# A selective scan beside a mixture of experts: loads reordered and brought forward, backward chunks gated in reverse, result stored by chunks

**Trace summary.** The page is one execution under the profiler, slowest core; times in us unless marked ns, Lnnn a source line. Parts: engine busy times, 40 slices in busy tenths (PEclk is TensorE's granted clock), DMA queues, the critical chain, the costliest instruction groups (busy, mean ns, idle before and its releaser), DMA issues. The chain is left out here.

```text
span 1492.8 us, 18241 instructions
## 1 busy us (share of the span) xinstructions
PE 994.9 (67%) x5865; PEld 327.3 (22%) x5865; DVE 1241.4 (83%) x1874; ACT 865.8 (58%) x1286; POOL 514.5 (34%) x472
## 2 busy tenths in 40 slices
PE   1439997888888888888888886243275555542444
PEld 0124331111111111111111112021043333310111
DVE  7975466899999999999999932899996666798996
ACT  3134557677777777777777786243454444553441
POOL 2311021300000000000000000698995666799894
PEclk7769996899999999999999998555566767675555
DMA  3004242300000000000000003764857675795530
GB/s 88 0 3 159 107 171 107 105 13 1 1 26 26 1 1 7 21 25 2 1 1 2 1 1 73 165 134 102 199 122 172 143 171 139 169 188 112 113 85 29
DMA packets 88785, 111.42 MB, mean 75 GB/s; under 512 B 15539, under 2 KB 46042, under 8 KB 88690
## 3 DMA queue, kind: packets, MB, share of 16 engines
q1 hardware_dynamic: 87666, 108.16, 29.1%
q0 software_dynamic: 1024, 2.10, 0.5%
HBM read 84.36 MB, written 25.56 MB: 74 GB/s over the span
## 5 line engine op out<-in xcount | busy, mean ns | idle before, releaser
L768 DVE TENSOR_REDUCE at_mpart<-psum 128x1 f32<-128x512 f32 x1024 | 637.8, 683 | 52.5 <-PE psum L915 49.2
L744 ACT ACTIVATE at_probs<-psum 128x1024 f32<-128x1024 f32 x512 | 495.2, 1021 | 147.3 <-PE psum L943 147.0
L1276 POOL TENSOR_TENSOR t_inject<-t_dus,t_bs 128x512 f32<-128x512 f32 x256 | 320.1, 1276 | 93.3 <-issue 38.9
L1642 PE MATMUL psum<-t_hc,stack 128*32 128x512 f32 x512 | 108.2, 930 | 254.5 <-DVE t_hc L1454 254.3
L956 PE MATMUL psum<-at_probs,at_vg 128*32 128x512 f32 x2048 | 274.7, 608 | 0.5 <-ACT at_probs L744 0.4
L915 PE MATMUL psum<-at_ks,at_qs 56*128 56x512 bf16 x1024 | 203.1, 393 | 94.0 <-DVE at_mpart L768 93.3
L1334 ACT ACTIVATE psum<-t_dts,aneg 128x512 f32<-128x512 f32 x256 | 175.9, 692 | 83.5 <-DVE t_hc L1454 39.3
L640 POOL CAST at_m<-at_mneg 128x16 bf16<-128x16 f32 x16 | 3.1, 196 | 584.3 <-DVE at_mneg L773 572.7
L1531 DVE TENSOR_TENSOR_SCAN psum<-psum,t_last,t_inject 128x512 f32<-128x512 f32 x142 | 178.8, 1277 | 11.9 <-issue 9.5
L943 PE MATMUL psum<-at_qs,at_ks 59*128 59x512 bf16 x1024 | 157.8, 380 | 9.7 <-ACT at_probs L744 8.2
L915 PEld LDWEIGHTS psum<-at_ks,at_qs 56*128 56x128 bf16 x1024 | 49.3, 93 | 424.2 <-DVE at_mpart L768 408.5
(11 more groups left out here) (241 smaller groups left out, 956.8 us busy)
## 6 DMA issues: line engine op xcount, KB each, us to landing
t_dts<-mp_dt_d SPq DMA_DIRECT2D x64, 256.0 KB, 6.1
t_dus<-mp_dtu_d SPq DMA_DIRECT2D x64, 256.0 KB
t_w<-in_w SPq DMA_DIRECT2D x46, 256.0 KB
t_bs<-mp_bc_d SPq DMA_DIRECT2D x128, 64.0 KB
t_cs<-mp_bc_d SPq DMA_DIRECT2D x128, 64.0 KB
mp_u_d<-mp_u SPq DMA_DIRECT2D x8, 512.0 KB, 5.1
mp_z_d<-mp_z SPq DMA_DIRECT2D x8, 512.0 KB, 4.9
mp_dt_d<-mp_soft_dt SPq DMA_DIRECT2D x8, 512.0 KB, 2.9
```

Of the source, the lines that this page charges most:

```text
L744: act.activation(probs[:, u_ % 2, p, :], s_pair[p], ACT.Exp, scale=float(HD) ** -0.5).then_inc(probs_ready, 1)
L768: dve.reduce_max(mpart[:, s % 2, 2 * jp + b, i, kc:kc + 1], ring[x % 3], AX.X).then_inc(ring_free, 1)
L1276: pool.tensor_tensor(inject[:, k % NI, :], dus[:, i % 2, j, :], bs[:, m % NBC, :], ALU.mult).then_inc(injected, 1)
L1642: mm = pe.matmul(y_bank[GC * j:GC * (j + 1), :], S.stack[:, :], hc[:, r % 2, j, :], start=False, stop=(q == NQ - 1), tile_position=(0, GC ...
```

**Starting point.**

- time, median of 3: 1499.34 us
- profiled execution: 1494.55 us, span 1492.8 us
- VectorE busy: 1241.4 us (83%)
- PE busy: 994.9 us (67%)
- ScalarE busy: 865.8 us (58%)
- GpSimd busy: 514.5 us (34%)
- DMA: 111.42 MB, mean 75 GB/s
- tail stage: from about 918 us to the end

**Task.**

```python
xn = _layernorm(x)
x = x + _L1_attn_ref(xn, ...) + _L1_ffn_ref(xn, ...)

# _L1_attn_ref: a selective scan (256 channels, 16 states) forward and on the flipped tokens
h = jnp.exp(dt_t[..., None] * A) * h + (dt_t * u_t)[..., None] * B_t[:, None, :]
y_t = jnp.einsum('bdn,bn->bd', h, C_t)
y = (ys + u * Dp) * _silu(z)                  # then y @ Wout.T
x + y_fwd + jnp.flip(y_bwd, axis=1)

# _L1_ffn_ref: attention with 16 heads, then one of 8 experts for each token
x = x + (o @ wo + bo)
hn2 = _layernorm(x, ln2_g, ln2_b)
idx = jnp.argmax(hn2 @ gate_w + gate_b, axis=-1)
mid = jax.nn.relu(hn2 @ w1[e] + b1[e]); y = mid @ w2[e] + b2[e]     # e = idx of the token
x + moe
```

**Patch.** In the tail the loads are split into four kinds (steps, u and z, B and C, experts) that SyncE issues in another order. The inputs of the first two blocks and the first five rows of B and C are loaded by the front stage after its fifth attention step, into a buffer that the stages share; waits on them leave the tail. The attention's projection, normalisation, routing, and the expert slots are placed some rounds later. Backward chunks are written into `gated` in reverse order of tokens, so that the copy to `nat` and the product with the flip matrix go. The result is stored in four parts by the tail, three of them while it still runs. The rows of `at_v` are laid out so that TensorE reads them without the copy to `oin`.

```diff
 # front stage, SyncE, loop over the attention steps s
+                if s == NCH:
+                    for st in (u_st, z_st, bc_st, dt_st, dtu_st):
+                        for done in st:
+                            sp.wait_ge(done, 16 * NN // len(st))
+                    for i in range(2):
+                        first.load_steps(S, sp, i, first_in[i], 0)
+                        first.load_steps(S, sp, i, first_in[2 + i], 1)
+                        first.load_uz(S, sp, i, first_in[4 + i])
+                    for m in range(Inputs.NBC):
+                        first.load_bc(S, sp, m, first_in[6 + m])
...
 # tail stage
-        FIRST_SLOT = 17
-        GATHER = 46
-        SCATTER = 10
+        FIRST_SLOT = 20
+        GATHER = 49
+        SCATTER = 13
...
+            def load_steps(i):
+                sp.wait_ge(decay_ready, PB * (i - 1))
+                feed.load_steps(S, sp, i, dt_in[i % 2], 0)
+                sp.wait_ge(injected, PB * (i - 1))
+                feed.load_steps(S, sp, i, du_in[i % 2], 1)
+
+            def load_uz(i):
+                sp.wait_ge(y_free, i - 1)
+                feed.load_uz(S, sp, i, uz_in[i % 2])
...
+            def store_out(c):
+                sp.wait_ge(emptied["dve"], EMPTIED[USE["O", NN - 1 - c]][1])
+                sp.wait_ge(res_c, NCH + c + 1)
+                part = slice(TPC * c, TPC * (c + 1))
+                sp.dma_start(natural(out)[:, part, :], S.res[:, part, :]).then_inc(stored, 16)
...
-            load_block(0)
-            for q in range(NQ):
-                load_bc(0, q)
...
             for r in range(NR):
-                if (n := chunk_at(r, -4)) is not None:
-                    load_block(NB * n)
-                if (n := chunk_at(r, 1)) is not None:
-                    load_block(NB * n + 1)
-                for q in range(NQ):
-                    if (n := chunk_at(r, q - 4)) is not None:
-                        load_bc(n, q)
+                i, rest = divmod(r, NQ)
+                if rest == 0 and 2 <= i + 1 < NN * NB:
+                    load_steps(i + 1)
+                if NBC <= r // 8 * NQ + NQ + r % 8 - 4 < NN * NQ and r % 8 >= 4:
+                    load_bc(r // 8 * NQ + r % 8)
+                if (s := slot_at(r, -2)) is not None:
+                    load_expert(s)
+                if rest == 1 and 2 <= i + 1 < NN * NB:
+                    load_uz(i + 1)
                 if r == SCATTER + 4:
                     for n in range(NX):
                         load_rows(n)
-                if (s := slot_at(r, -4)) is not None:
-                    load_expert(s)
                 if (s := slot_at(r, 4)) is not None:
                     store_result(s)
...
+                if GATHER + 9 <= r < GATHER + 11:
+                    store_out(NCH - 1 - (r - GATHER - 9))
+                if r == 61:
+                    store_out(1)
+            store_out(0)
+            sp.wait_ge(stored, 16 * NCH)
...
 # VectorE, gate(i)
-                dve.tensor_tensor(gated[:, n % 2, b, :], uz[:, i % 2, 1, :], y_bank, ALU.mult).then_inc(y_free, 1)
+                in_order = gated[:, n % 2, b, :] if n < NCH else gated[:, n % 2, b, ::-1]
+                dve.tensor_tensor(in_order, uz[:, i % 2, 1, :], y_bank, ALU.mult).then_inc(y_free, 1)
...
 # VectorE, loop over the steps k
                 if 2 <= k < 2 + NCH:
-                    attended_out(k - 2)
-                    standardize(k - 2)
-                if k == 24:
+                    attention_sums(k - 2)
+                if k == 6:
+                    variances()
+                if 9 <= k < 9 + NCH:
+                    attended_out(k - 9)
+                    standardize(k - 9)
+                if k == 14:
+                    numbers()
+                if k == 36:
                     for c in range(NCH):
                         logits(c)
-                if k == 25:
+                if k == 37:
                     choose()
...
 # TensorE
-            def flip(n):
-                out = take("F", n)
-                pe.wait_ge(emptied["act"], EMPTIED[USE["O", n]][1])
-                pe.matmul(out, S.flip[:, :], nat[:, :], start=True, stop=True).then_inc(side_full, 1)
...
 # after the tail
-                sp.dma_start(natural(out), S.res[:, :, :]).then_inc(out_done, 16)
-                sp.wait_ge(out_done, 16)
```

More of the change, by code:

```diff
@@ L88, in layer0_stage @@
         ti = sb("l0_ti", [P, T], I32)
[L89 to L94, removed]
+        turns, whole, sinT, cosT, p_re, p_im, xr, xk = (S.shared[:, T * i:T * (i + 1)] for i in range(8))
         s_mix = dx = sb("l0_dx", [P, T])
-        xr = sb("l0_xr", [P, T])
-        xk = sb("l0_xk", [P, T])
         sig = sb("l0_sig", [P, T])
@@ L381, with __init__, part, load_steps @@
 NN = 2 * NCH
+class Inputs:
+    ND, NBC = 2, 5
+    def __init__(self, S):
+        def part(at, size, form, **sizes):
+            return S.shared[:, at * CH:(at + size) * CH].rearrange(form, **sizes)
+        self.dts = part(0, 8, "p (n j t) -> p n j t", n=2, j=NJ)
+        self.dus = part(8, 8, "p (n j t) -> p n j t", n=2, j=NJ)
+        self.uz = part(16, 4, "p (n m t) -> p n m t", n=2, m=2)
+        self.bs = part(20, self.NBC, "p (n t) -> p n t", t=CH)
+        self.cs = part(20 + self.NBC, self.NBC, "p (n t) -> p n t", t=CH)
+    def load_steps(self, S, sp, i, done, what):
+        n, b = divmod(i, NB)
+        d, c = divmod(n, NCH)
+        src = (S.dt_d, S.dtu_d)[what][d][P * b:P * (b + 1), c * CH:(c + 1) * CH].rearrange("(j p) t -> p j t", p=GC)
+        for s in range(SP4):
+            sp.dma_start((self.dts, self.dus)[what][GC * s:GC * (s + 1), i % 2, :, :], src).then_inc(done, 16)
+    def load_uz(self, S, sp, i, done):
+        n, b = divmod(i, NB)
+        d, c = divmod(n, NCH)
+        for m, src in enumerate((S.u_d, S.z_d)):
+            sp.dma_start(self.uz[:, i % 2, m, :], src[d][P * b:P * (b + 1), c * CH:(c + 1) * CH]).then_inc(done, 16)
+    def load_bc(self, S, sp, m, done):
+        n, q = divmod(m, NQ)
+        d, c = divmod(n, NCH)
+        for s in range(SP4):
+            for t, off in ((self.bs, 0), (self.cs, NS)):
+                row = off + SP4 * q + s
+                sp.dma_start(t[GC * s:GC * (s + 1), m % self.NBC, :],
+                             S.bc_d[d][row:row + 1, c * CH:(c + 1) * CH].to_broadcast([GC, CH])).then_inc(done, 16)
 def front_stage(nc, S, dr):
@@ L427, in front_stage @@
         xm = sb("mp_xm", [P, 2, KC - 1 + CH])
-        u, z = sb("mp_u", [P, NUS, NB, CH]), sb("mp_z", [P, 2, NB, CH])
-        soft_dt = sb("mp_soft_dt", [P, 2 * 4 * NB * CH])
+        u = S.shared[:, 0:12 * CH].rearrange("p (n b t) -> p n b t", n=NUS, b=NB)
+        z = S.shared[:, 12 * CH:16 * CH].rearrange("p (n b t) -> p n b t", n=2, b=NB)
+        soft_dt = S.shared[:, 16 * CH:32 * CH]
+        first = Inputs(S)
         soft, dt = (soft_dt[:, 4 * NB * CH * i:4 * NB * CH * (i + 1)].rearrange("p (m b t) -> p m b t", m=4, b=NB)
                     for i in range(2))
-        parts = [t[:, :].bitcast(BF16)[:, 0:3 * T].rearrange("p (i t) -> p i t", i=3) for t in (probs_all, soft_dt)]
+        parts = [t.bitcast(BF16)[:, 0:3 * T].rearrange("p (i t) -> p i t", i=3) for t in (probs_all[:, :], soft_dt)]
         bcx = sb("mp_bcx", [BC + DR, 2, CH])
@@ L455, in front_stage @@
         u_st, dtu_st = [sem(f"mp_u_st{n}") for n in range(NN)], [sem(f"mp_dtu_st{n}") for n in range(NN)]
+        first_in = [sem(f"first_in{i}") for i in range(4 + 2 + Inputs.NBC)]
         late_in, consts, aexp_ready = sem("late_in"), sem("late_consts"), sem("late_aexp")
@@ L612, in _ @@
             sp.wait_ge(late_in, 16 * 7)
-            for st in (u_st, z_st, bc_st, dt_st, dtu_st):
-                for s in st:
-                    sp.wait_ge(s, 16 * NN // len(st))
+            for i in range(4):
+                sp.wait_ge(first_in[i], 16 * SP4)
+            for i in range(2):
+                sp.wait_ge(first_in[4 + i], 16 * 2)
+            for m in range(Inputs.NBC):
+                sp.wait_ge(first_in[6 + m], 16 * 2 * SP4)
         @block.gpsimd
@@ L1001, in _, with tail_stage @@
             turn_out(NSTEP - 1)
-def tail_stage(nc, S, dr):
+def tail_stage(nc, S, dr, out):
     with ExitStack() as ctx:
@@ L1023, in tail_stage @@
         NR = NK // NJ
-        ND, NI, NHP, NBC = 4, 4, 3, 5
+        ND, NI, NHP, NBC = 4, 4, 3, Inputs.NBC
         W, NX = 4, 4
         XT = -(-NSLOT // NX)
-        FIRST_SLOT = 17
-        GATHER = 46
-        SCATTER = 10
+        FIRST_SLOT = 20
+        GATHER = 49
+        SCATTER = 13
         def at(k):
@@ L1059, in uses_beside @@
                 keys.append(("O", n))
-            if (n := chunk_at(r, 12)) is not None and n >= NCH:
-                keys.append(("F", n))
             if (s := slot_at(r, 1)) is not None:
@@ L1067, in uses_beside @@
                 keys.append(("T", s))
-            if r < 2:
-                keys += [("N", 2 * r), ("N", 2 * r + 1)]
             if 3 <= r < 5:
```

(144 more changed lines are left out.)

6 lines of the change are left out of this document (removed).

**Estimate beforehand.** VectorE was taken to pace the 256-step scan, stalling about once per block while DMA engines, 0.90 busy, bring the next inputs. 10 + 46 + 4 - 3 = 57 us gained, so 1442 us, range 1420 to 1466.

**After the run.** Change in run time: -3.5%.

The changed kernel takes 1446.68 us (median of 4 runs, 1444.86 to 1447.9), the kernel before 1498.91 us beside it: ratio 0.9649, 95% interval 0.9628 to 0.9671. That is 52 us less; 1442 us had been forecast, with a range of 1420 to 1466. The profiled execution has a span of 1444.0 us, 48.8 us less than the 1492.8 us of before.

A forecast was written before the change was run, and what follows sets the result against it.

The forecast's parts named there:

- Start: Between 920 and 940 us VectorE idles 11.3 us; with inputs already in SBUF the scan begins at once, 10 us gained.
- Middle: Seven waits ahead of the scan cost 60.5 us; issuing loads some rounds earlier removes about three quarters, 46 us.
- the 0.90 assumed: Experts' stage: DMA share at which 26.5 us of DMA work needs 29.5 us, so 8.5 of 11.2 us idle can go.
- End: After the scan: removing copy and flip saves 2.8 us, a last store of a quarter perhaps 1 to 2: 4 us.
- The failed step: Attention: early loads, 7.5 MB on the queue that also places its maxima, may hold up one step, costing 3 us.
- The other side: Experts' stage: weights reach in-order TensorE late, none of 60.5 us goes, six blocks wait 12.6 us more; slower 0.04.

**Why the prediction was right in the main and missed one term.**

**Main cause.** The kernel became 52 us faster (1498.91 to 1446.68) because the tail's single issuing engine, SyncE, now comes to the next block's loads in time. In the kernel before, expert weights were requested four rounds ahead, and their buffer wasn't free yet. SyncE waited there for 42.6 us (2.3 after the change) while the scan's inputs stood behind it, and VectorE stalled 10 to 13 us in each of five blocks of that stage. The new order of loads put alone into the kernel before gave 43.9 us; the old order put back into the changed kernel cost 38.9 us. With only the weights' place put back 26.4 us came back, with only the blocks' rounds 12.7. Start and end gave 15.6 us more, of which a delay of the attention took 12.2.

**Middle, forecast 46 us: right in size and cause, loose in the means.** The step said that one in-order queue reaches the loads late, that three quarters of 60.5 us of waits can go, and that the moved bytes limit the rest. The long waits ahead of the scan fell by 48.4 us, to 12.1, and 45.4 us are left for the middle once the other parts are taken off. Over 1100 to 1300 us the transfers went from 150 to 191 GB/s at shares of 0.75 to 0.87, which stays under the 0.90 assumed; that the bytes limit what is left isn't shown. The step also said that a block's loads are issued "some rounds earlier". In the program only the steps of every second block are, by one round; the others and B and C keep their rounds. What mostly changed is what stands ahead of them: the weights, asked for two rounds later. The step called VectorE the engine that sets the pace; GpSimd was as full (24.00 of 24 us in the dense stretch, VectorE 23.62).

**Start, forecast 10 us: right, for this pair of kernels.** VectorE's idle time between the attention and the first scan fell from 13.75 to 3.79 us. It isn't what the early loads are worth in the changed kernel: with the projection now among the scans, leaving them out would make a gap of 25.0 us. Without them the kernel took 1452.85 us, and with them, but out of the attention's way, 1433.73.

**End, forecast 4 us: 5.6 us.** From the last gate to the end 14.2 us became 8.6. By the two timelines 2.9 of these are the copy and the flip, 1.2 the four adds that became one, and 1.5 the smaller last store (4.85 us from its issue to the end before, 3.4 after). The forecast had no term for the adds. No run took these apart.

**The failed step: the early loads may hold up one attention step, 3 us.** The mechanism was right, the size was not: the attention ends 12.2 us later, and with the B and C rows loaded two steps later the kernel took 1433.73 us, 13 us less (10 by the ratios to the kernel before). The step named the 7.5 MB on the queue, but gave the 3 us without a working. What it lacked is the length of the loads set against the slack: SyncE issues the 60 transfers in 42 us, and from its being free (434.9 us) to the rows of maxima being ready (464.6 us) there are 30. The difference, 12 us, is the delay, and TensorE waited 11.2 us in one piece. The bytes would have given it too: at the 194 GB/s that the DMA engines moved in these 42 us, 7.9 MB need 41. No run separates the two limits.

**The sum.** 10 + 46 + 4 - 3 = 57 was forecast; 10.0 + 45.4 + 5.6 - 12.2 = 48.8 us is what the two profiled executions show (45.4 being the remainder), and 52 us the medians. The time came out 5 us above the forecast, well within the range.

**The other side** (weights behind a whole block's loads arrive late, 1564 us) didn't come. Two rounds are enough for the weights: SyncE asked for them once the buffer was nearly free, so no earlier request would have been served.

**What to carry to other kernels.**

Where one engine issues all transfers in program order, sort them by when their buffers come free, not by how early one would like them: a request placed before its buffer is free is no earlier for it, and makes everything behind it late (here 26 us, of 39 for the whole order). When loads are moved into an idle stretch, compare the time that issuing and moving them takes with the slack before the same engine's next small, urgent transfer (42 against 30 us here), and split them where it doesn't fit (10 to 13 us here). To price work moved off a gap, look at what else filled the gap and where that goes.

**What the runs showed of the hardware that wasn't expected.**

Issuing is not free, and its price varies. In the kernel with the early loads in two lots, 40 transfers of 64 KB took SyncE 19.4 us, 0.48 us each; in the changed kernel, where the DMA engines were full, they took 23.95 us, 0.60 each. Four transfers of 256 KB were issued in 1.75 us at the start of the early loads, and later in 6.02 and in 2.02 us, with DMA shares of 0.98 (440 to 450 us) and 1.05 (450 to 460 us). So full DMA engines alone don't set the price, and what does stays open.

The hole in the attention costs more than its wait. The step grew by 54.5 - 41.2 = 13.3 us for one wait of 11.2 us. In the windows of the changed kernel the granted clock falls from 1.00 to 0.69 while TensorE is idle, and is 0.63 in the next 10 us of matmuls, that is, between the levels of 1.2 and 2.4 GHz:

```profile
470.00:480.00 10.00, 0.00 (x0) 0.00 (x0) 1.20 (x2) 0.00 (x0) 0.00 (x0) 0.69 0.64 141
480.00:490.00 10.00, 8.55 (x46) 1.54 (x46) 5.66 (x9) 5.98 (x7) 0.00 (x0) 0.63 0.21 66
490.00:500.00 10.00, 8.43 (x65) 2.13 (x61) 9.68 (x18) 7.04 (x8) 0.00 (x0) 1.00 0.07 27
```

By 490 us it is 1.00 again. That the remaining 2 us are the price of the slower clock is argued from these rows, not tested.
